# Rolling the second mixture of experts into hardware loops, with two slot buffers in place of three

## The chip, the cores and the metric

The kernel runs on one core of one Trainium2 chip. The metric is the device time of one execution in microseconds (us); lower is better. The engines are PE (TensorE: matmuls and transposes, PEld is its weight load), DVE (VectorE), ACT (ScalarE), POOL (GpSimd) and SP (SyncE, which here issues nearly all DMAs). PE's clock has two levels, 1.2 and 2.4 GHz; a profile shows the granted one as 0.50 or 1.00.

## What is computed

Two layers over x of shape (2, 1024, 128), each `x = x + s * silu(g)`, where s is an attention branch and g a mixture of experts, both on the layer norm of x. Layer 0 is causal softmax attention with 16 heads and 8 experts with top 2. Layer 1 is a cumulative-phase mixer and 8 experts with a capacity of 64 rows in each of 8 groups, so 512 slots per expert:

```
dispatch, combine = _gating_top2(logits, C)
expert_inputs = einsum('GSEC,GSM->EGCM', dispatch, x)
layer_w0 = einsum('EGCM,EMH->EGCH', expert_inputs, w0_kernel)     # M = 128, H = 688
layer_w1 = einsum('EGCM,EMH->EGCH', expert_inputs, w1_kernel)
hidden = gelu(layer_w0, approximate=True) * layer_w1
expert_outputs = einsum('EGCH,EHM->EGCM', hidden, wo_kernel)
out = einsum('EGCM,GSEC->GSM', expert_outputs, combine)
```

## The kernel before

All five engines have programs of their own, written out by hand, and meet at semaphores in the table `Z` and a few lists beside it. Each engine works strictly in the order in which its program is written; nothing reorders it.

The change concerns the experts of layer 1. GpSimd first scatters every token row (128 values, its gate weight and its destination) into a table of slots in DRAM, `xs[1]`, 512 rows per expert. For each expert e:

- SP loads the weights into one of two sets of buffers, `ew[e % 2]` (`load_expert`: w0 and w1 of 128 x 688, wo in two pieces, L363 to L366), once the down-projection of expert e - 2 has counted up `ew_free`. It loads the 512 slot rows into `xb1` (`load_slots`, L370), which has three buffers.
- PE transposes the four tiles of slots (`turn_in1`, L1322) into PSUM, ACT copies them to `xT1` (`x_copy1`, L567). In six chunks of 115 or 114 columns PE multiplies by w0 and w1 (`up1`, L1332 and L1335), ACT takes the gelu (`gelu1`, L573), DVE the product (`hidden1`, L984). 24 matmuls go back down (`down1`, L1344), DVE scales by the gate (`result1`, L992) and counts up `y1_done`, and GpSimd scatters the rows of results (L434).

PE's order sets the interleaving: chunks 0 and 1 of expert e, then `down1` of expert e - 1, then chunks 2 to 5 of e, then the transposes for e + 1. Before expert 2, PE also does the column sums of the mixer's layer norm (L1363) and transposes them (L1370); these stand behind the transposes for expert 2.

In SP's program the three first slot loads come together. After that, in the turn for expert e, the slots of e are issued first, once `y1_done` has reached e - 2, and then the weights of e, once `ew_free` has reached e - 1. So behind the weights of e come the slots of e + 1.

The first block of experts (layer 0, 40 blocks of 128 rows) is built of hardware loops (`Fori`) on all five engines already; PE's loop there has 8 blocks in its body (L1225 and L1228 up, L1212 and L1237 transposes, L1246 down), and SP loads one block of slots per step (L344).

Of the kernel before, what the change touches and what calls it, by code (L numbers as in the profile page):

```python
# [7 lines left out]
ALU = mybir.AluOpType  # L8
# [6 lines left out]
P = 128  # L15
# [7 lines left out]
E = 8  # L23
# [77 lines left out]
def build(nc, x, WQ, WK, WV, WO, gate, w1, w2, w3, WomT, b_om, log_scale, gamma, beta, W1T, b1, W2T, b2,  # L101
# [10 lines left out]
    with ExitStack() as ctx:  # L112
# [87 lines left out]
        yb1 = region(6144 + 12 * ROW, 8 * ROW).rearrange("p (s m c) -> p s m c", s=2, m=4)  # L200
        xT1 = region(6144 + 20 * ROW, 1024).rearrange("p (s c) -> p s c", s=2)
        assert 6144 + 20 * ROW + 1024 <= 10240
        sums = shared[:, 0:1024].rearrange("p (a t) -> p a t", a=2)
        vecs = sb("vecs", [P, 16])

# [58 lines left out]
        def _(sp):  # L264
# [92 lines left out]
                sp.dma_start(yb[:, tiles, :], ys[0][T + c * S:T + (c + 1) * S, :].rearrange("(n p) d -> p n d", p=P)).then_inc(ld_y[c], 16)  # L357


            def load_expert(e):  # L360
                s = e % 2
                for w, k in enumerate((w0k, w1k)):
                    sp.dma_start(ew[s][w], k[e, :, :]).then_inc(w_in[s], 16)  # L363
                sp.dma_start(ew[s][2][0:115, 0:4, :],
                             wok[e, 0:460, :].rearrange("(k p) m -> p k m", p=115)).then_inc(w_in[s], 16)
                sp.dma_start(ew[s][2][0:114, 4:6, :],  # L366
                             wok[e, 460:H1, :].rearrange("(k p) m -> p k m", p=114)).then_inc(w_in[s], 16)
# [27 lines left out]
        @block.gpsimd  # L395
        def _(pool):
            pool.memset(parts_k[:, 3, :], 0.0).then_inc(Z["k_zero"], 1)
            pool.memset(V, 1.0).then_inc(Z["v_ones"], 1)
            pool.memset(mpart[:, :, :], -BIG).then_inc(Z["mem_set"], 1)
            pool.memset(MP, 0.0).then_inc(Z["mem_set"], 1)  # L400

            for s in range(3):
                pool.wait_ge(Z["mem_set"], 2 + s)
                pool.memset(QK[96:99, s, :, 1, :], 1.0).then_inc(Z["mem_set"], 1)

            def scatter_rows(l):
# [24 lines left out]
            for e in range(E):  # L431
                pool.wait_ge(Z["y1_done"], e + 1)
                for m in range(4):
                    pool.indirect_dma_start(  # L434
                        ys[1], bass.IndirectOffsetOnAxis(ap=yb1[:, e % 2, m, ID_META:ROW].bitcast(I32), axis=0),
                        yb1[:, e % 2, m, 0:D], None).then_inc(y1_out[e % 2], 16)


        @block.scalar
        def _(act):  # L440
# [146 lines left out]
                act.wait_ge(Z["sum_ps"], a + 1)  # L587
                act.copy(sums[:, a, :], psO[:, 512 * a:512 * a + 512]).then_inc(Z["sum_sb"], 1)
            sqrt_of(3)
            for e in range(2, E):  # L590
                for k in range(HT):
                    gelu1(e, k)
                if e < E - 1:
                    x_copy1((e + 1) % 2, e + 1)

            for c in range(4):
                act.wait_ge(Z["rb_ps"], c + 1)
# [12 lines left out]
        def _(dve):  # L610
# [376 lines left out]
            def result1(s, e, uses):  # L987
                dve.wait_ge(Z["ew_free"], e + 1)
                if not isinstance(uses, int) or uses:
                    dve.wait_ge(y1_out[s], 64 * uses)  # L990
                for m in range(4):
                    dve.tensor_scalar(yb1[:, s, m, 0:D], psM[:, 1, P * m:P * m + P], xb1[:, e % 3, m, W_META:ID_META], None, ALU.mult)  # L992
                dve.tensor_copy(yb1[:, s, :, ID_META:ROW].bitcast(I32), xb1[:, e % 3, :, ID_META:ROW].bitcast(I32)).then_inc(Z["y1_done"], 1)  # L993

            turned_tokens()
            summed(0, tmpA)
# [17 lines left out]
            for e in range(3, E):  # L1014
                for k in range(HT):
                    hidden1(e % 2, e, k)
                    if k == 1:
                        result1((e - 1) % 2, e - 1, (e - 1) // 2)
            result1(1, E - 1, E // 2 - 1)


# [31 lines left out]
        def _(pe):  # L1053
# [260 lines left out]
            pe.wait_ge(Z["om_done"], 4)  # L1314


            def turn_in1(e):
                pe.wait_ge(e1_in[e % 3], 16 * (e // 3 + 1))
                if not isinstance(e, int) or e >= 1:
                    pe.wait_ge(Z["a1_sb"], e)  # L1320
                for m in range(4):
                    ins = pe.transpose(psM[:, 0, P * m:P * m + P], xb1[:, e % 3, m, 0:D], ident)  # L1322
                ins.then_inc(Z["a1_ps"], 1)

            def up1(s, e, k, uses):
# [22 lines left out]
            turn_in1(0)  # L1348
            for k in range(HT):
                up1(0, 0, k, 1)  # L1350
            turn_in1(1)
            for k in range(HT):
                up1(1, 1, k, 1)
                if k == 1:
                    down1(0, 0)
            turn_in1(2)

            pe.wait_ge(Z["wg_done"], 1)
            for a, src in enumerate(([ctxT[:, c, :] for c in range(4)], [tmpA, tmpB, cosT, sinT])):
# [9 lines left out]
                for n in range(4):  # L1369
                    ins = pe.transpose(psO[:, 512 * a + P * n:512 * a + P * n + P], sums[:, a, P * n:P * n + P], ident)  # L1370
            ins.then_inc(Z["st_ps"], 1)
            for e in range(2, E):
                for k in range(HT):
                    up1(e % 2, e, k, e // 2 + 1)
                    if k == 1:
                        down1((e - 1) % 2, e - 1)
                if e < E - 1:
                    turn_in1(e + 1)
            down1(1, E - 1)


# [91 lines left out]
```

## Time and profile before

| | |
|---|---|
| three runs | 892.75, 897.44, 898.27 us |
| median | 897.44 us |
| profiled execution | 892.75 us, with a span of 890.9 us |
| PE busy | 72% of the span |
| mean granted PE clock of the span | 0.864 |

The span runs from the first to the last instruction of the profiled execution; all times in rows are us from its start. A time in a row is followed by a duration. Engines wait for each other all the time, and idle time of an engine that is not the bottleneck costs nothing. The name "arena" covers one big buffer in which nearly all tiles lie, and "banks" all of PSUM, so lines and not names tell what an instruction does.

### The profile page before, as it was taken

To read this page: it belongs to the slowest core of one execution; us is meant where nothing else is said; L and a number is where in the kernel's file an instruction comes from. 1 tells how busy PE (TensorE), PEld (TensorE's weight loads), DVE (VectorE), ACT (ScalarE), POOL (GpSimd) and SP (SyncE) were. 2 spreads that over 40 slices of the span, in tenths; PEclk is the share of its full clock that TensorE was granted. 3 is DMA by queue.
4 is the path that set the end of the run, shared out by engine and by line. 5 is a ranking of instruction groups with operands and counts; after the bars stand their busy time and mean duration, and the time that the engine had idled before them with its cause. 6 is when DMAs were issued, how large, how long until landed. Compare 5 with 4: busy or idle time off the path is not lost.

```text
span 890.9 us, 12048 instructions
## 1 busy us (share of the span) xinstructions
PE 645.6 (72%) x4072; PEld 344.3 (39%) x4073; DVE 446.0 (50%) x1009; ACT 331.1 (37%) x651; POOL 165.9 (19%) x147
## 2 busy tenths in 40 slices
PE   0809169999999899851879999922400699999996
PEld 0503023444434444310446666621200255655644
DVE  6509258786877867700013333326778444233325
ACT  0600044656656656611544444423020253222123
POOL 7000000000000000175003333310388011122120
PEclk9955579999999999965889999966555799999999
DMA  2244295101102010011321111061010122233031
GB/s 74 83 165 156 84 301 186 61 22 63 45 30 72 23 53 2 8 52 38 93 71 43 42 42 42 29 170 29 21 36 30 45 73 72 72 110 93 13 106 48
DMA packets 54074, 62.31 MB, mean 70 GB/s; under 512 B 6568, under 2 KB 37160, under 8 KB 53896
## 3 DMA queue, kind: packets, MB, share of 16 engines
q1 hardware_dynamic: 49672, 52.67, 19.1%
q0 software_dynamic: 4352, 8.99, 3.0%
q8 instruction: 30, 0.49, 0.2%
q14 instruction: 20, 0.16, 0.1%
HBM read 47.74 MB, written 20.59 MB: 77 GB/s over the span
## 4 chain that ended last, share of the span: by engine, by line
PE 46%; SPq 15%; DMA 15%; DVE 9%; POOL 5%; issue 4%; another core or an unknown queue 3%; ACT 2%; DVEq 0%; ACTq 0%; POOLq 0%
SPq L296 9%; DMA arena<-k_parts 7%; PE banks L1174 5%; POOL slots L412 5%; PE banks L1344 5%; PE banks L1246 4%; PE banks L1225 4%; PE banks L1228 4%; DMA arena<-in_L_ffn_wo_kernel_dram 4%; PE banks L1123 3%; PE banks L1395 3%; PE banks L1139 3%; PE banks L1332 3%; PE banks L1335 3%
## 5 line engine op out<-in xcount | busy, mean ns | idle before, releaser
L749 DVE TENSOR_REDUCE mpart<-banks 128x1 f32<-128x512 f32 (+3 forms) x384 | 187.6, 551 | 97.5 <-PE banks L1139 76.5
L483 ACT ACTIVATE arena<-banks 128x512 f32<-128x512 f32 (+3 forms) x384 | 165.6, 496 | 142.9 <-PE banks L1126 111.4
L1123 PE MATMUL banks<-arena 99*128 99x512 bf16 (+3 forms) x384 | 124.7, 340 | 56.6 <-DMA arena<-arena 24.5
L1139 PE MATMUL banks<-arena 96*128 96x512 bf16 (+3 forms) x384 | 129.7, 354 | 36.9 <-DMA arena<-k_parts 29.7
L412 POOL DMA_INDIRECT slots<-rows_a,posn x32 | 38.0, 1186 | 416.2 <-DVE posn L726 358.1
L1123 PEld LDWEIGHTS banks<-arena 99*128 99x128 bf16 x384 | 37.5, 99 | 128.8 <-ACT arena L483 56.6
L1174 PE MATMUL banks<-arena 128*9 128x512 f32 (+3 forms) x768 | 78.5, 513 | 0.7 <-ACT arena L483 0.4
L1139 PEld LDWEIGHTS banks<-arena 96*128 96x128 bf16 x384 | 38.0, 100 | 100.2 <-DVE mpart L749 38.1
L798 DVE TENSOR_TENSOR arena<-banks,arena 128x512 f32<-128x512 f32 x40 | 27.7, 692 | 86.6 <-PE banks L1228 86.6
L984 DVE TENSOR_TENSOR arena<-banks,arena 115x512 f32<-115x512 f32 (+1 forms) x48 | 32.9, 691 | 61.8 <-PE banks L1335 43.5
L423 POOL DMA_INDIRECT results<-arena x40 | 38.3, 957 | 132.4 <-DVE arena L808 132.4
L573 ACT ACTIVATE arena<-banks 115x512 f32<-115x512 f32 (+1 forms) x48 | 28.5, 597 | 83.8 <-PE banks L1332 82.6
L1142 PE MATMUL banks<-bc 128*128 128x128 bf16 x256 | 58.6, 232 | 0.0
L1126 PE MATMUL banks<-bc 128*128 128x128 bf16 x256 | 57.2, 225 | 0.0
L434 POOL DMA_INDIRECT results<-arena x32 | 32.4, 1013 | 128.0 <-DVE arena L993 120.6
L1332 PE MATMUL banks<-arena 128*115 128x512 f32 (+1 forms) x96 | 50.7, 610 | 5.5 <-DMA arena<-in_L_ffn_wo_kernel_dram 4.0
L1335 PE MATMUL banks<-arena 128*115 128x512 f32 (+1 forms) x96 | 49.9, 602 | 0.0
L1344 PEld LDWEIGHTS banks<-arena 115*128 115x128 f32 (+1 forms) x384 | 44.1, 191 | 5.1 <-issue 3.4
L1344 PE MATMUL banks<-arena 115*128 115x128 f32 (+1 forms) x384 | 44.3, 275 | 0.8 <-DVE arena L984 0.8
L1055 PE MATMUL banks<-C,rows_a 128*128 128x128 f32 x32 | 6.7, 369 | 51.9 <-DVE rows_a L622 51.9
L1246 PEld LDWEIGHTS banks<-arena 128*128 128x128 f32 x320 | 39.0, 192 | 13.1 <-issue 13.1
L1246 PE MATMUL banks<-arena 128*128 x320 | 42.5, 276 | 1.6 <-ACT arena L520 1.6
(223 smaller groups left out, 857.8 us busy)
## 6 DMA issues: line engine op xcount, KB each, us to landing
arena<-q_parts SPq DMA_DIRECT2D x96, 64.0 KB
arena<-k_parts SPq DMA_DIRECT2D x32, 192.0 KB
arena<-in_L_ffn_w_kernel_dram SPq DMA_DIRECT2D x16, 344.0 KB
arena<-in_L_ffn_experts_w_dram SPq DMA_DIRECT2D x2, 2048.0 KB, 16.4
arena<-results SPq DMA_DIRECT2D x8, 512.0 KB, 6.1
slots<-in_pad_rows_dram SPq DMA_DIRECT2D x1, 2600.0 KB, 15.7
arena<-slots SPq DMA_DIRECT2D x40, 65.0 KB
slots<-in_pad_rows_dram SPq DMA_DIRECT2D x1, 2080.0 KB, 21.6
```

Of the source, the lines that this page charges most:

```text
L296: sp.dma_start(QK[32 * q:32 * q + 32, slot, j, 0, :], bass.AP(qscr.tensor, q * P * T + h * DK * T + b * S, [[0, 4], [T, DK], [1, S]])).the ...
L412: pool.indirect_dma_start(xs[l], bass.IndirectOffsetOnAxis(ap=posn[:, a, n:n + 1], axis=0), rows[a][:, n, :], None).then_inc(Z["scattered" ...
L483: act.activation(Pr[:, r % 2, j, 512 * half:512 * half + n], ring_e[e % 3][:, 0:n], ACT.Exp, scale=SCALE).then_inc(Z["e_free"], 1)
L749: dve.tensor_reduce(mpart[:, j * QT + i, half:half + 1], ps[:, 0:n], AX_X, ALU.max).then_inc(Z["m_free"], 1)
L1123: ins = pe.matmul(ring_e[e % 3][:, 0:n], QK[0:99, slot, j, 1, P * kt:P * kt + P], QK[0:99, slot, j, 0, q:q + n], start=True, stop=half > 0)
L1139: ins = pe.matmul(ps[:, 0:n], QK[0:96, slot, j, 0, P * i:P * i + P], QK[0:96, slot, j, 1, 512 * half:512 * half + n], start=True, stop=not ...
L1142: ins = pe.matmul(ps[:, n - P:n], ident_b, upper_b, start=False, stop=True)
L1174: ins = pe.matmul(psO[32 * j:32 * j + DK + 1, q0:q1], V[:, QT * b + kt, HG * hq + j, :], Pr[:, r % 2, j, q0 - P * kt:q1 - P * kt], start=( ...
L1246: ins = pe.matmul(psO[:, 512:512 + D], hT0[:, c % 2, P * k:P * k + P], w2_sb[:, bass.ds(e * 512 + k * P, P)], start=(k == 0), stop=(k == 3))
L1332: pe.matmul(psE[0:hn, k % 2, 0:512], ew[s][0][:, h0:h0 + hn], xT1[:, s, :], start=True, stop=True).then_inc(Z["g1_ps"], 1)
L1335: pe.matmul(psE[0:hn, k % 2, 512:1024], ew[s][1][:, h0:h0 + hn], xT1[:, s, :], start=True, stop=True).then_inc(Z["u1_ps"], 1)
L1344: ins = pe.matmul(psM[:, 1, P * m:P * m + P], hT1[0:hn, s, k, P * m:P * m + P], ew[s][2][0:hn, k, :], start=(k == 0), stop=(k == HT - 1))
```

## The change

The loop over the experts of layer 1 becomes a hardware loop on every engine: on SP over experts 2 to 7, on GpSimd over 0 to 7, on PE and ACT over 2 to 5, on DVE over 3 to 6, each with two experts in the body and the remainder written out. Since buffers now alternate with the body's two halves, `xb1` has two buffers in place of three. Only experts 0 and 1 have their slots loaded ahead. In SP's loop the weights of an expert come first and its own slots after them, behind a wait for `y1_done` of the expert two before.

```diff
-        xb1 = region(6144, 12 * ROW).rearrange("p (s m c) -> p s m c", s=3, m=4)
+        xb1 = region(6144, 8 * ROW).rearrange("p (s m c) -> p s m c", s=2, m=4)
...
-        e1_in = [sem(f"e1_in{i}") for i in range(3)]
+        e1_in = [sem(f"e1_in{i}") for i in range(2)]
...
-            def load_expert(e):
-                s = e % 2
+            def load_expert(s, e):
+                first = bass.ds(e, 1)
...
-            def load_slots(e):
-                sp.dma_start(xb1[:, e % 3, :, :],
-                             xs[1][e * 4 * P:(e + 1) * 4 * P, :].rearrange("(m p) c -> p m c", p=P)).then_inc(e1_in[e % 3], 16)
-            load_expert(0)
-            load_expert(1)
+            def load_slots(s, e):
+                sp.dma_start(xb1[:, s, :, :],
+                             xs[1][bass.ds(e * 4 * P, 4 * P), :].rearrange("(m p) c -> p m c", p=P)).then_inc(e1_in[s], 16)
+            load_expert(0, 0)
+            load_expert(1, 1)
             sp.wait_ge(Z["scattered"], 16 * 4 * NT)
-            for e in range(3):
-                load_slots(e)
-            for e in range(2, E):
-                if e >= 3:
-                    sp.wait_ge(Z["y1_done"], e - 2)
-                    load_slots(e)
-                sp.wait_ge(Z["ew_free"], e - 1)
-                load_expert(e)
+            load_slots(0, 0)
+            load_slots(1, 1)
+            with sp.Fori(0, E // 2 - 1) as i:
+                for s in range(2):
+                    sp.wait_ge(Z["ew_free"], 2 * i + s + 1)
+                    load_expert(s, 2 * i + s + 2)
+                    sp.wait_ge(Z["y1_done"], 2 * i + s + 1)
+                    load_slots(s, 2 * i + s + 2)
...
-            for e in range(2, E):
+            with act.Fori(0, E // 2 - 2) as i:
+                for s in range(2):
+                    for k in range(HT):
+                        gelu1(2 * i + s + 2, k)
+                    x_copy1(1 - s, 2 * i + s + 3)
+            for e in range(E - 2, E):
...
-            turn_in1(2)
+            turn_in1(0, 2, 2)
...
-            for e in range(2, E):
+            with pe.Fori(0, E // 2 - 2) as i:
+                for s in range(2):
+                    for k in range(HT):
+                        up1(s, 2 * i + s + 2, k, i + 2)
+                        if k == 1:
+                            down1(1 - s, 2 * i + s + 1)
+                    turn_in1(1 - s, 2 * i + s + 3, i + 2 + s)
+            for e in range(E - 2, E):
                 for k in range(HT):
-                    up1(e % 2, e, k, e // 2 + 1)
+                    up1(e % 2, e, k, E // 2)
```

SP's order before, from the first slot loads on: the last two of the three, then the turn of expert 2 (four weight DMAs) and, behind it, the slots of expert 3 and the first weights of expert 3 (L363 and L364, L366: weights; L370: slots).

```order
L370 DMA arena<-slots 128x4x130 x2
L363 DMA arena<-in_L_ffn_w_kernel_dram 128x688 [waits ew_free]
L363 DMA arena<-in_L_ffn_w_kernel_dram 128x688
L364 DMA arena<-in_L_ffn_wo_kernel_dram 115x4x128
L366 DMA arena<-in_L_ffn_wo_kernel_dram 114x2x128
L370 DMA arena<-slots 128x4x130 [waits y1_done]
L363 DMA arena<-in_L_ffn_w_kernel_dram 128x688 [waits ew_free]
```

The same place after the change, one half of the loop's body: the weights of an expert, then the slots of that same expert. An ISA row is a register instruction.

```order
L370 DMA arena<-slots 128x4x130
L377 UNCONDITIONAL_BRANCH
L377 ISA
L363 ISA [waits ew_free]
L363 DMA arena<-in_L_ffn_w_kernel_dram 128x688 x2
L364 DMA arena<-in_L_ffn_wo_kernel_dram 115x4x128
L366 ISA
L366 DMA arena<-in_L_ffn_wo_kernel_dram 114x2x128
L370 ISA [waits y1_done]
L370 DMA arena<-slots 128x4x130
```

The kinds and their order are the same; what moved is which expert's slots the L370 row fetches, and one of the loads ahead of the loop is gone.

PE's order before, where expert 2 turns into expert 3: the last chunk of `up1`, the transposes of the slots (L1322, which wait for the slots on `e1_in0`), then the first chunk of the next expert, which waits for the weights (`w_in1`) and for ACT's copy (`a1_sb`).

```order
L1332 MATMUL banks<-arena 114x512 [waits act1_done]
L1335 MATMUL banks<-arena 114x512 [waits hid1_done]
L1322 MATMUL banks<-C,arena 128x128 [waits a1_sb,e1_in0]
L1322 MATMUL banks<-C,arena 128x128 x3
L1332 MATMUL banks<-arena 115x512 [waits act1_done,a1_sb,w_in1]
L1335 MATMUL banks<-arena 115x512 [waits hid1_done]
```

The same place after it, in the loop's body (L1344 and L1347 are what L1332 and L1335 were, L1334 what L1322 was):

```order
L1344 MATMUL banks<-arena 114x512 [waits act1_done]
L1347 MATMUL banks<-arena 114x512 [waits hid1_done]
L1330 REGISTER_ALU
L1334 MATMUL banks<-C,arena 128x128 [waits a1_sb,e1_in1]
L1334 MATMUL banks<-C,arena 128x128 x3
L1341 REGISTER_ALU [waits w_in1]
L1343 ISA [waits a1_sb]
L1344 MATMUL banks<-arena 115x512 [waits act1_done]
L1347 MATMUL banks<-arena 115x512 [waits hid1_done]
```

Nothing changed place here; register instructions stand between, and the waits for weights and copy are taken by them.

ACT's order after the change, at the start of its loop: the load of the gelu's table stands inside the body, so it runs in each of the two turns; before, it stood once ahead of expert 2.

```order
L592 UNCONDITIONAL_BRANCH
L592 ISA
L574 REGISTER_ALU [waits g1_ps]
L575 ACT_TABLE_LOAD
L575 ACTIVATE arena<-banks 115x512 [waits hid1_done]
L572 REGISTER_ALU
L575 ACTIVATE arena<-banks 115x512 [waits hid1_done,g1_ps]
```

What moved is the table load alone; the activations keep their order.

## Rows read from the trace of the kernel before

**Rows 1.** The page: busy time of each engine; PE's tenths in 40 slices.

```profile
PE 645.6 (72%) x4072; PEld 344.3 (39%) x4073; DVE 446.0 (50%) x1009; ACT 331.1 (37%) x651; POOL 165.9 (19%) x147
PE   0809169999999899851879999922400699999996
```

**Rows 2.** The chain that ended last, experts 3 and 7: start, us, engine, line.

```profile
747.11 6.99 DMA arena<-in_L_ffn_wo_kernel_dram
754.14 1.11 PE banks L1332 x2
...
822.58 1.08 PE banks L1332 x2
```

**Rows 3.** Timeline, 784 to 806 us; in brackets the idle time before.

```profile
791.87 5.52 PE L1344 MATMUL banks<-arena 115*128 115x128 f32 x48
...
799.51 2.19 SPq L370 DMA_DIRECT2D arena<-slots  x1
...
804.10 0.60 PE L1322 MATMUL banks<-C,arena 128*128 128x128 f32 x4
...
804.73 0.59 ACT L567 COPY arena<-banks 128x512 f32<-128x512 f32 x1 [0.70 <-PE banks L1322]
...
805.50 0.69 PE L1332 MATMUL banks<-arena 128*115 128x512 f32 x1 [0.81 <-DMA arena<-in_L_ffn_wo_kernel_dram]
```

**Rows 4.** Timeline of SP: weight issues for experts 2, 3, 6 and 7.

```profile
721.40 0.83 SPq L363 DMA_DIRECT2D arena<-in_L_ffn_w_kernel_dram  x2
...
745.87 0.82 SPq L363 DMA_DIRECT2D arena<-in_L_ffn_w_kernel_dram  x2
...
797.42 0.82 SPq L363 DMA_DIRECT2D arena<-in_L_ffn_w_kernel_dram  x2
...
814.58 0.82 SPq L363 DMA_DIRECT2D arena<-in_L_ffn_w_kernel_dram  x2
```

**Rows 5.** SP's DMA queue, 805.0 to 805.5, then 805.5 to 806.0: packets, MB, share.

```profile
q1 hardware_dynamic: 97, 0.05, 33.8%
...
q1 hardware_dynamic: 34, 0.02, 10.9%
```

**Rows 6.** Timeline from 692 us: the first load of slots and its use.

```profile
693.94 1.49 SPq L370 DMA_DIRECT2D arena<-slots  x3
...
696.92 1.09 PE L1322 MATMUL banks<-C,arena 128*128 128x128 f32 x4 [51.78 <-DMA arena<-slots]
...
698.77 2.03 PE L1332 MATMUL banks<-arena 128*115 128x512 f32 x2 [0.77 <-ACT arena L567]
```

**Rows 7.** Timeline near expert 2's transposes; SP's DMA queue, 729.0 to 729.5.

```profile
728.08 0.60 PE L1322 MATMUL banks<-C,arena 128*128 128x128 f32 x4
...
728.61 7.07 PE L1363 MATMUL banks<-arena,ones_d 128*32 128x512 f32 x64
...
q1 hardware_dynamic: 59, 0.03, 19.7%
```

**Rows 8.** Instructions on the slots, first block: duration ns min/median/max, first and last start.

```profile
L344 SPq DMA_DIRECT2D arena<-slots x40: 332/333/436, 449.1 to 561.0; - x40
```

**Rows 9.** Timeline of PE in the first expert block, eight blocks apart.

```profile
519.63 1.02 PE L1225 MATMUL banks<-arena 128*128 x2
...
544.90 1.02 PE L1225 MATMUL banks<-arena 128*128 x2
```

**Rows 10.** Line L573: table loads, duration ns, first and last start.

```profile
L573 ACT ACT_TABLE_LOAD  x2: 1283/1283/1283, 698.6 to 738.2; - x2
```

**Rows 11.** Stretches: busy us of the engines; last the granted clock, DMA share, GB/s.

```profile
364.50:368.00 3.50, 1.52 (x13) 0.33 (x12) 3.10 (x9) 1.09 (x3) 0.00 (x0) 1.00 0.00 0
368.00:371.40 3.40, 3.40 (x23) 1.23 (x21) 2.94 (x19) 1.47 (x4) 0.00 (x0) 0.51 0.04 11
...
580.00:583.00 3.00, 1.75 (x13) 1.53 (x14) 0.41 (x2) 0.90 (x2) 1.13 (x2) 1.00 0.09 26
...
740.00:790.00 50.00, 47.48 (x226) 29.57 (x225) 18.48 (x47) 12.42 (x22) 11.50 (x12) 1.00 0.33 96
```

More of the change, by code:

```diff
@@ L357, in _ @@
                 sp.dma_start(yb[:, tiles, :], ys[0][T + c * S:T + (c + 1) * S, :].rearrange("(n p) d -> p n d", p=P)).then_inc(ld_y[c], 16)
-            def load_expert(e):
-                s = e % 2
+            def load_expert(s, e):
+                first = bass.ds(e, 1)
                 for w, k in enumerate((w0k, w1k)):
-                    sp.dma_start(ew[s][w], k[e, :, :]).then_inc(w_in[s], 16)
+                    sp.dma_start(ew[s][w], k[first, :, :].rearrange("e m h -> m (e h)")).then_inc(w_in[s], 16)
@@ L364, in load_expert @@
                 sp.dma_start(ew[s][2][0:115, 0:4, :],
-                             wok[e, 0:460, :].rearrange("(k p) m -> p k m", p=115)).then_inc(w_in[s], 16)
+                             wok[first, 0:460, :].rearrange("e (k p) m -> p (e k) m", p=115)).then_inc(w_in[s], 16)
                 sp.dma_start(ew[s][2][0:114, 4:6, :],
-                             wok[e, 460:H1, :].rearrange("(k p) m -> p k m", p=114)).then_inc(w_in[s], 16)
-            def load_slots(e):
-                sp.dma_start(xb1[:, e % 3, :, :],
-                             xs[1][e * 4 * P:(e + 1) * 4 * P, :].rearrange("(m p) c -> p m c", p=P)).then_inc(e1_in[e % 3], 16)
@@ L372, in _ @@
-            load_expert(0)
-            load_expert(1)
-            sp.wait_ge(Z["scattered"], 16 * 4 * NT)
-            for e in range(3):
-                load_slots(e)
-            for e in range(2, E):
-                if e >= 3:
-                    sp.wait_ge(Z["y1_done"], e - 2)
-                    load_slots(e)
-                sp.wait_ge(Z["ew_free"], e - 1)
-                load_expert(e)
+                             wok[first, 460:H1, :].rearrange("e (k p) m -> p (e k) m", p=114)).then_inc(w_in[s], 16)
@@ L430, in _ @@
             scatter_rows(1)
[L431 to L436, printed above, removed]
+            with pool.Fori(0, E // 2) as i:
+                for s in range(2):
+                    pool.wait_ge(Z["y1_done"], 2 * i + s + 1)
+                    pool.nop(nofuse=True)
+                    for m in range(4):
+                        pool.indirect_dma_start(
+                            ys[1], bass.IndirectOffsetOnAxis(ap=yb1[:, s, m, ID_META:ROW].bitcast(I32), axis=0),
+                            yb1[:, s, m, 0:D], None).then_inc(y1_out[s], 16)
         @block.scalar
@@ L593, in _ @@
                 if e < E - 1:
-                    x_copy1((e + 1) % 2, e + 1)
+                    x_copy1(1, E - 1)
             for c in range(4):
@@ L991, in result1 @@
                 for m in range(4):
-                    dve.tensor_scalar(yb1[:, s, m, 0:D], psM[:, 1, P * m:P * m + P], xb1[:, e % 3, m, W_META:ID_META], None, ALU.mult)
-                dve.tensor_copy(yb1[:, s, :, ID_META:ROW].bitcast(I32), xb1[:, e % 3, :, ID_META:ROW].bitcast(I32)).then_inc(Z["y1_done"], 1)
+                    dve.tensor_scalar(yb1[:, s, m, 0:D], psM[:, 1, P * m:P * m + P], xb1[:, s, m, W_META:ID_META], None, ALU.mult)
+                dve.tensor_copy(yb1[:, s, :, ID_META:ROW].bitcast(I32), xb1[:, s, :, ID_META:ROW].bitcast(I32)).then_inc(Z["y1_done"], 1)
             turned_tokens()
@@ L1013, in _ @@
                     result1(1, 1, 0)
[L1014 to L1018, printed above, removed]
+            with dve.Fori(0, E // 2 - 2) as i:
+                for s in range(2):
+                    for k in range(HT):
+                        hidden1(1 - s, 2 * i + s + 3, k)
+                        if k == 1:
+                            result1(s, 2 * i + s + 2, i + 1)
+            for k in range(HT):
+                hidden1(1, E - 1, k)
+                if k == 1:
+                    result1(0, E - 2, E // 2 - 1)
             result1(1, E - 1, E // 2 - 1)
@@ L1314, in _, with turn_in1 @@
             pe.wait_ge(Z["om_done"], 4)
-            def turn_in1(e):
-                pe.wait_ge(e1_in[e % 3], 16 * (e // 3 + 1))
+            def turn_in1(s, e, uses):
+                pe.wait_ge(e1_in[s], 16 * uses)
                 if not isinstance(e, int) or e >= 1:
@@ L1346, in down1 @@
                 ins.then_inc(Z["ew_free"], 1)
-            turn_in1(0)
+            turn_in1(0, 0, 1)
             for k in range(HT):
                 up1(0, 0, k, 1)
-            turn_in1(1)
+            turn_in1(1, 1, 1)
             for k in range(HT):
@@ L1371, in _ @@
             ins.then_inc(Z["st_ps"], 1)
-            for e in range(2, E):
+            with pe.Fori(0, E // 2 - 2) as i:
+                for s in range(2):
+                    for k in range(HT):
+                        up1(s, 2 * i + s + 2, k, i + 2)
+                        if k == 1:
+                            down1(1 - s, 2 * i + s + 1)
+                    turn_in1(1 - s, 2 * i + s + 3, i + 2 + s)
+            for e in range(E - 2, E):
                 for k in range(HT):
-                    up1(e % 2, e, k, e // 2 + 1)
+                    up1(e % 2, e, k, E // 2)
                     if k == 1:
@@ L1377, in _ @@
                 if e < E - 1:
-                    turn_in1(e + 1)
+                    turn_in1(1, E - 1, E // 2)
             down1(1, E - 1)
```

8 lines of the change are left out of this document (4 added, 4 removed).

## The prediction, written before the changed kernel was run

> **What bounds the kernel now.** I read the page's busy shares first [rows 1]: PE is busy for 72% of the span, everything else for half or less, and from slice 33 on, where the second expert block and the last matmuls stand, PE is at 9 tenths or more (6 in the last slice). Then the chain that ended last, over the eight experts of layer 1 [rows 2]. It names transfers of weights of up to 7.0 us, but that is how a chain is followed back, not time in which PE stood still: the timeline of one expert [rows 3] shows PE at work without a break until 804.1, then on four transposes (L1322) until 804.7, and then idle for 0.81 us. In that gap ScalarE copies the transposed slots (L567, 804.73 to 805.32), and PE goes on at 805.50. So from expert 3 on the period is PE work plus one short gap: of the five issues of an expert's weights, each right behind the end of a down-projection, the first is at 745.87, the fourth at 797.42 and the last at 814.58 [rows 4]; the first matmuls with these weights are at 754.14, 805.50 and 822.58 [rows 2, 3]. From the release of the weight buffer to the first matmul it is 8.27, 8.08 and 8.00 us. I go on with 8.08. Four periods take 68.71 us, 17.2 each, of which some 9.1 lie between first matmul and next release.
>
> Two things end at nearly the same time there: the copy, and the weights. PE's idle 0.81 us is put down to the last weight transfer, and 0.18 us after the end of the copy is also what PE needs after a copy. Both have no slack. What does have slack is the transfer of the slots: those fetched at 799.51 [rows 3] are for the expert after next, so their landing time bounds nothing.
>
> **What the change does to the loads.** With two buffers in place of three, the slots that SP fetches behind the weights of expert e are those of e itself, not of e + 1. SP's order and its waits stay: release of the weight buffer, four weight DMAs, then y1_done, then the slots. Nothing moves forward in time, but the same transfer is now wanted by the transposes at the end of expert e - 1, at 804.10 on this expert's clock. When does it land? Its issue takes SP 2.19 us from 799.51 [rows 3], against 1.49 for three such issues at the start [rows 6], so it stands in a queue behind the weights. The packets of SP's queue [rows 5] are 97 in 805.0 to 805.5 and 34 in 805.5 to 806.0; none after. PE had all its weights at 805.50, so those last 34 are slots, and their semaphore is complete after them. I take 806.2, that is 8.8 us after the release at 797.42; the ends of this estimate are 8.1 (the weights' own) and 9.1 us (0.5 us after the last packets). The first expert of this kind shows the same: release 721.40 [rows 4], the queue's last packets (59) between 729.0 and 729.5 [rows 7], so a landing near 729.8, 8.4 us.
>
> **From landing to the first matmul.** Today transposes that start at 804.10 give a first matmul at 805.50: 1.40 us at full clock. At half clock, from a standing start, it was 696.92 to 698.77, 1.85 us [rows 6]. I take 1.5 with the pick-up of the semaphore, so the first matmul comes 8.8 + 1.5 = 10.3 us after release in place of 8.08: **+2.2 us**.
>
> **Register instructions.** The rolled loops put register arithmetic ahead of waits and DMAs. On SP, a DMA from a register address took 0.333 us in the first expert block [rows 8], beside 0.41 for each fixed DMA of weights here [rows 4]: no dearer, but two or three small instructions stand before the slots' issue. I take +0.3 us on their landing; bounds: 0 (the slots queue behind the weights anyway) and 0.6. On PE two register instructions stand between the copy's wait and the first matmul inside the loop: +0.15 us, bounds 0 and 0.4. Together +0.45 us: **+2.65 us for each of experts 3 to 7, 13.3 us**. Everywhere else PE runs ahead of what it waits for, and the row that says what a loop costs there is the first expert block, which is rolled already on all five engines: from 519.63 to 544.90 PE does eight blocks, one turn of its loop with the back edge, in 3.16 us each, and idles nowhere [rows 9]. So I cost the loops of DVE, ACT and GpSimd, and the back edges, at nothing; a PE loop that had no such cover would show it as gaps between L1332 and L1335.
>
> ACT gets one table load more: the load now stands inside its loop and so runs twice there, 1.28 us each [rows 10]. The added one delays gelu(4, 0). PE needs that only at the third chunk of expert 4, behind the 5.5 us of a down-projection [rows 3]: nothing. If the down-projection did not lie between, it would cost 1.3 us once. GpSimd's scatter of results waits for the same y1_done as before and feeds only the last loads; PE has 35 us of work after it: nothing.
>
> **Expert 2** is different. Its slots, loaded ahead today with those of 0 and 1, are now issued at the time of 723.32 and land near 729.8 + 0.3. turn_in1(0, 2, 2) stands on PE ahead of 7.07 us of column sums (L1363), and today its transposes start at 728.08 [rows 7]. PE is in order, so the sums, the sqrt chain behind them and the first matmul of expert 2 wait too: 730.2 - 728.08 = **+2.1 us**. One load less at the start brings nothing: PE waits for the first of the three.
>
> So waits and registers give 13.3 + 2.1 = 15.4 us.
>
> **The clock.** After the change PE stands from 804.3 to the new first matmul near 808.1, with 0.6 us of transposes in it: some 3.8 us. Today's 1.4 us from transposes to matmul never cost the clock: 1.00 from 740 to 790 [rows 11], where three of them lie. Longer lulls did: between 364.5 and 368.0 PE was busy for 1.52 of 3.5 us (1.83 us idle in one piece), and 368.0 to 371.4 was granted 0.51, the level of 1.2 GHz; Against it: 580 to 583, busy for 1.75 of 3 us, kept 1.00 [rows 11]. The new lull is emptier than either. At the lower level a pair of L1332 took 2.03 us [rows 6] and at the upper 1.11 [rows 2], so a stretch like that one of 3.4 us costs up to 1.7 us where PE is at work throughout, and nearer 0.9 where it begins in the lull. I take a fall behind nearly every expert at 1.2 us, five times: **+6 us**; bounds 0 and 9.
>
> The likeliest sum is 15.4 + 6 = 21.4 us. The profiled execution took 892.75 (span 890.9); it was the fastest of three, the others were 897.44 and 898.27. On its own time the sum gives 914.1, on the median 918.8. I take **918**. What a measurement can tell from no change is about 1%, here 906.4 and 888.5.
>
> **Rivals.** (1) The slots land late, but the clock holds: 15.4 us, 912.8 on the median. For it speaks the stretch 580 to 583; against it that the new lull holds only transposes. 0.24.
>
> (2) Not slower. The slots' packets may mix with the weights' and be complete before PE turns to them. It decides at a landing 6.7 us after release (804.10); then only register instructions remain, under 1 us, as the weights are just in time. For it: a lone load of slots took 3.0 us from issue at 693.94 to its use at 696.92 [rows 6], though it had no weights ahead of it; from 799.51 that gives 802.5. Against: the 34 packets after 805.5. Time: 897 to 899. 0.08. The Trainium skill, "DMA: Bandwidth & Descriptors", section "Queues, rings and completion order", says that completion is not first in, first out per issuing engine, so a later transfer may be complete before an earlier one; the weights' end at 805.5 before the slots' shows order kept here, at least for these. The same page's "Rules for kernel authors" says to issue a DMA early and wait on it late; that speaks against this change, and the trace agrees with the third buffer doing just that.
>
> (3) The loops cost more than their cover: if every register DMA of SP costs 0.2 us more and PE's entry into its loop stalls, another 1 us for each of six experts and 2 once: 926. 0.06.
>
> (4) Faster: the slots of two experts instead of three at the start and fewer instructions to fetch relieve the queues, and the weights, which are just in time, come earlier. It can gain no more than the 0.8 us gap, less the copy, per expert: under 4 us, 893. 0.02.
>
> My forecast keeps 0.60. **Range** 908 to 926: it takes in the forecast with the bounds of the landing and the clock, rival 1, and the edge of rival 3. Slower by over 1%: 0.60 + 0.24 + 0.06 = 0.90. Rivals 2 and 4 share the rest; neither reaches 888.5 by its own price, so within 1% has 0.09 and faster 0.01.
>
> **What would show it.** In the profile after, PE's wait before the transposes (L1334 there) is put down to the DMA of the slots, five times some 2 to 2.5 us and once about 2; the first matmul comes 10.5 to 11 us after SP's weight issue, the period is 19.8 us or, with the clock, about 21; the granted clock drops in several slices of 33 to 38. Wrong would be: no wait there (rival 2), gaps inside the chunks (rival 3), clock at 1.00 throughout (rival 1). Up to 690 us nothing may move.

## The result and the profile after

| | before | after |
|---|---|---|
| median | 896.78 us | 919.49 us |
| lowest and highest of 4 runs each | 892.75, 898.27 | 914.70, 926.10 |
| ratio, 95% interval | | 1.0253 (1.0210 to 1.0297) |

The change costs 22.7 us. The forecast was 918.

One thing must be said before the profile after is read. Its span is 887.1 us, less than that of before, while the four runs of the table had spans of 912.6 us and more. The difference doesn't lie in the changed part. In every other profile shown here, ScalarE stands still for 19 to 30 us in the attention of layer 0, and PE with it for most of that, while GpSimd scatters rows; in this one execution they do not. The same stretch, 384 to 420 us, in the views by stretch, first before, then after (PE's busy time is the first number behind the length; the granted clock is the third from the end):

```profile
384.00:420.00 36.00, 8.23 (x36) 2.42 (x36) 1.10 (x4) 3.46 (x8) 23.93 (x25) 0.56 0.15 48
```

```profile
384.00:420.00 36.00, 25.89 (x201) 13.63 (x199) 2.19 (x8) 18.44 (x44) 24.89 (x26) 0.92 0.45 131
```

So I compare from the first load of slots of layer 1 to the end of the span. Before, that is 693.94 [rows 6] to 890.9, 196.96 us. After, SP's timeline has that load, and the issues of weights (L363) and slots (L370) behind it, here:

```profile
664.80 0.95 SPq L370 DMA_DIRECT2D arena<-slots  x2
692.37 0.84 SPq L363 DMA_DIRECT2D arena<-in_L_ffn_w_kernel_dram  x2
...
719.17 0.83 SPq L363 DMA_DIRECT2D arena<-in_L_ffn_w_kernel_dram  x2
721.25 1.91 SPq L370 DMA_DIRECT2D arena<-slots  x1
741.40 0.83 SPq L363 DMA_DIRECT2D arena<-in_L_ffn_w_kernel_dram  x2
...
762.37 0.83 SPq L363 DMA_DIRECT2D arena<-in_L_ffn_w_kernel_dram  x2
...
807.01 0.83 SPq L363 DMA_DIRECT2D arena<-in_L_ffn_w_kernel_dram  x2
```

664.80 to 887.1 is 222.3 us: **25.3 us more, all of it in the eight experts of layer 1.** Four periods, 719.17 to 807.01, take 87.84 us, 21.96 each; before it was 17.18 [rows 4].

One of these turns in full, from the timeline after, 764 to 786 us (compare [rows 3]):

```profile
764.46 2.17 SPq L370 DMA_DIRECT2D arena<-slots  x1
...
768.03 1.02 PE L1347 MATMUL banks<-arena 128*114 128x512 f32 x2
...
771.69 0.66 PE L1334 MATMUL banks<-C,arena 128*128 128x128 f32 x4 [2.63 <-DMA arena<-slots]
772.38 0.59 ACT L569 COPY arena<-banks 128x512 f32<-128x512 f32 x1 [3.55 <-PE banks L1334]
...
773.10 2.05 PE L1344 MATMUL banks<-arena 128*115 128x512 f32 x2 [0.75 <-ACT arena L569]
...
774.93 1.92 PE L1347 MATMUL banks<-arena 128*115 128x512 f32 x2
...
776.64 1.91 PE L1344 MATMUL banks<-arena 128*115 128x512 f32 x2
...
779.64 5.52 PE L1356 MATMUL banks<-arena 115*128 115x128 f32 x48
...
785.34 0.83 SPq L363 DMA_DIRECT2D arena<-in_L_ffn_w_kernel_dram  x2
```

Three things are to be seen. PE is through with expert 4's last chunk at 769.05 and stands for 2.63 us until the slots of expert 5 are there. The copy and the gap behind it are as before. And then the first three pairs of matmuls take 1.9 to 2.05 us in place of 1.02 to 1.1: they run at the lower clock. SP's queue delivers its last packets just ahead of 771.69; the queue view, 770.5 to 771.0 and 771.0 to 771.5:

```profile
q1 hardware_dynamic: 58, 0.03, 19.8%
```

```profile
q1 hardware_dynamic: 10, 0.00, 3.0%
```

PE's waits after, 690 to 830 us (total us, times, longest). Before, PE waits for slots once only, for the very first ones [rows 6]; after, that first wait lies ahead of this window:

```profile
PE banks L1334 <- DMA arena<-slots: 13.6, 6, 2.7
PE banks L1344 <- ACT arena L569: 2.3, 3, 0.8
PE banks L1344 <- issue: 1.4, 2, 0.7
```

And the clock, in stretches after (third number from the end), against 1.00 from 740 to 790 before [rows 11]. The first three lie each behind one of the waits, the fourth behind the third:

```profile
728.00:734.80 6.80, 6.04 (x10) 2.46 (x10) 0.69 (x1) 1.18 (x2) 0.00 (x0) 0.50 0.00 0
751.90:755.30 3.40, 3.40 (x5) 1.27 (x4) 0.20 (x1) 1.88 (x2) 0.00 (x0) 0.50 0.00 0
772.40:779.20 6.80, 6.11 (x7) 2.35 (x8) 0.69 (x1) 1.76 (x3) 0.00 (x0) 0.50 0.00 0
...
779.20:785.20 6.00, 6.00 (x51) 5.74 (x50) 0.69 (x1) 0.00 (x0) 0.00 (x0) 1.00 0.00 0
```

On the page after, PE's row and that of its clock show it as a string of eights where [rows 1] has PE at nine tenths:

```profile
PE 651.5 (73%) x4072; PEld 347.3 (39%) x4073; DVE 446.4 (50%) x1009; ACT 332.4 (37%) x652; POOL 165.0 (19%) x147
...
PE   0809169999999889885999999024008888888996
...
PEclk9955579999999999998899999566558998888998
```

PE is busy for longer than before (651.5 against 645.6 us, and 655.8 in the other profile of this kernel, experiment 9) with the same 4072 instructions: a busy share that stays high hides a slow clock.

### The profile page after: what moved, and what is told of

It reads as the page before. It is cut to its first block, busy times and chain, and to the rows that moved or that the text cites. A ratio compares the mean times of both kernels' runs of the same rounds, so it can differ in the third digit from the quotient of the medians.

```text
span 887.1 us, 12227 instructions
## 1 busy us (share of the span) xinstructions
PE 651.5 (73%) x4072; PEld 347.3 (39%) x4073; DVE 446.4 (50%) x1009; ACT 332.4 (37%) x652; POOL 165.0 (19%) x147
## 4 chain that ended last, share of the span: by engine, by line
PE 44%; DMA 16%; SPq 14%; DVE 10%; POOL 9%; issue 5%; ACT 1%; DVEq 0%; POOLq 0%; ACTq 0%
SPq L296 9%; POOL slots L412 9%; DMA arena<-k_parts 7%; DMA arena<-slots 5%; PE banks L1356 5%; PE banks L1237 4%; PE banks L1258 4%; PE banks L1240 4%; PE banks L1186 3%; PE banks L1344 3%; PE banks L1414 3%; PE banks L1151 3%; PE banks L1347 3%; PE banks L1135 2%; DVE mpart L756 2%
## 5 line engine op out<-in xcount | busy, mean ns | idle before, releaser
L1135 PE MATMUL banks<-arena 99*128 99x512 bf16 (+3 forms) x384 | 122.4, 334 | 32.1 <-DMA arena<-arena 25.0
L1186 PE MATMUL banks<-arena 128*9 128x512 f32 (+3 forms) x768 | 75.1, 494 | 0.7 <-ACT arena L485 0.4
L1344 PE MATMUL banks<-arena 128*115 128x512 f32 (+1 forms) x96 | 57.0, 679 | 5.2 <-ACT arena L569 3.0
L1334 PE MATMUL banks<-C,arena 128*128 128x128 f32 x32 | 6.0, 316 | 67.2 <-DMA arena<-slots 67.2
L1347 PE MATMUL banks<-arena 128*115 128x512 f32 (+1 forms) x96 | 54.4, 651 | 0.0
```

Source lines behind the costliest of these rows:

```text
L1135: ins = pe.matmul(ring_e[e % 3][:, 0:n], QK[0:99, slot, j, 1, P * kt:P * kt + P], QK[0:99, slot, j, 0, q:q + n], start=True, stop=half > 0)
L1186: ins = pe.matmul(psO[32 * j:32 * j + DK + 1, q0:q1], V[:, QT * b + kt, HG * hq + j, :], Pr[:, r % 2, j, q0 - P * kt:q1 - P * kt], start=( ...
L1344: pe.matmul(psE[0:hn, k % 2, 0:512], ew[s][0][:, h0:h0 + hn], xT1[:, s, :], start=True, stop=True).then_inc(Z["g1_ps"], 1)
L1347: pe.matmul(psE[0:hn, k % 2, 512:1024], ew[s][1][:, h0:h0 + hn], xT1[:, s, :], start=True, stop=True).then_inc(Z["u1_ps"], 1)
```

## The experiments

Each kernel was timed beside the kernel before on the same chip; "release" is SP's first issue of weights (L363) for an expert. Experiments 1 to 4 and their expectations came first, 5 to 8 followed from them, 9 to 11 closed what was left of the clock.

**1. Two buffers, nothing rolled.** The kernel before, all its loops unrolled as they were, with two slot buffers and SP's order of the changed kernel:

```diff
-            for e in range(3):
+            for e in range(2):
                 load_slots(e)
             for e in range(2, E):
-                if e >= 3:
-                    sp.wait_ge(Z["y1_done"], e - 2)
-                    load_slots(e)
                 sp.wait_ge(Z["ew_free"], e - 1)
                 load_expert(e)
+                sp.wait_ge(Z["y1_done"], e - 1)
+                load_slots(e)
```

> Nothing is rolled; only the number of slot buffers (two) and SP's order (weights of e, then slots of e) are those of the changed kernel. Theory A (the late slots are everything, the rolled loops cost about nothing): 917 to 920, as the changed kernel. Rival (the loops and register instructions carry a part): 0.45 us for each of six experts less, 916.8 or below; if they carried most of it, near 900.

Measured: 919.37 us (919.06 to 919.79) against 894.20, ratio 1.0262 (1.0212 to 1.0313); the changed kernel's was 1.0253. PE's waits, 725 to 875 us:

```profile
PE banks L1321 <- DMA arena<-slots: 14.1, 6, 3.3
```

The loops have no share in the loss that could be measured; two buffers, with the order of loads that came with them, have it all.

**2, 10, 11. Matmuls in the gap.** The changed kernel, with three, two or one matmul whose result nobody uses (128x128 by 128x512) put ahead of each wait for slots from expert 3 on. They are no part of the computation, and the slots come no earlier; only the clock should notice:

```diff
+                for _ in range(busy):
+                    pe.matmul(psO[:, 0:512], ident, ctxT[:, 0, 0:512], start=True, stop=True)
                 pe.wait_ge(e1_in[s], 16 * uses)
```

> The changed kernel, and ahead of each wait for slots from expert 3 on PE does three matmuls of 128x128 by 128x512 whose result nobody reads, some 2.6 us at full clock, within the 2.8 us in which it would stand. Theory A (the clock falls because PE stands in that lull, and costs 6 to 11 us in all): the granted clock stays at 1.00 from expert 3 to 7 and the time is 909 to 913. Rival (the clock falls for another reason, or its cost is hidden in the waits): the time stays at 917 to 921.

> As e2 with two filler matmuls (1.7 us) in place of three. In e2 PE went from its last filler straight to the transposes, so three fillers may have been longer than the wait they cover. Theory A (they were, and 1.7 us still keep the clock): PE waits 0.3 to 0.9 us for the slots, the clock stays at 1.00, and the time is 0.5 to 2 us below e2: 909.5 to 911. Rival (the rest of the lull is enough to lower the clock): 914 or more with stretches at 0.50.

> As e2 with one filler (0.86 us): PE stands some 1.5 us ahead of the transposes and 0.8 after them. Theory A (the emptier the lull, the more often the clock falls): some falls, 911 to 917, between e10 and the changed kernel. Rival (any filler suffices): as e10.

Measured:

| | median us (range) | before | ratio (95%) |
|---|---|---|---|
| three | 911.45 (908.93 to 915.50) | 894.20 | 1.0166 (1.0113 to 1.0219) |
| two | 910.32 (906.54 to 911.14) | 894.67 | 1.0157 (1.0120 to 1.0194) |
| one | 911.86 (910.32 to 919.79) | 894.67 | 1.0178 (1.0147 to 1.0209) |

**PE does more work, and the kernel is 8 to 9 us faster.** With three, the timeline shows that the fillers (L1333) fill the gap and the transposes follow with no wait:

```profile
782.47 2.74 PE L1333 MATMUL banks<-arena,C 128*128 128x512 f32 x6
785.04 0.60 PE L1338 MATMUL banks<-C,arena 128*128 128x128 f32 x4
786.41 1.11 PE L1348 MATMUL banks<-arena 128*115 128x512 f32 x2 [0.77 <-ACT arena L569]
```

With two, a rest of the wait stays, and the clock holds nevertheless. Four of the five turns with fillers wait 0.57 to 1.80 us, more than the 0.3 to 0.9 expected, and one does not wait; the longest wait in this view, 2.0 us, is that of expert 2, which has no fillers. PE's waits, 720 to 870, then the stretch 756 to 865:

```profile
PE banks L1338 <- DMA arena<-slots: 6.4, 5, 2.0
```

```profile
756.00:865.00 109.00, 99.99 (x457) 60.32 (x456) 29.96 (x62) 23.56 (x39) 20.26 (x22) 1.00 0.23 66
```

So the kernel with two fillers is the changed one without its clock losses: 15.65 us over the kernel before. With one filler the clock falls behind some of the waits and not behind others (0.94 over the same stretch), and its runs come in two groups, 910.3 to 913 and 918.5 to 919.8. The profiled run was of the slower group (918.5 us), so the groups may be runs in which the clock fell and runs in which it held; only one profile of this kernel was taken, and that is not shown.

**3. Slots ahead of the weights.** The changed kernel with SP's two pairs of lines exchanged:

```diff
-                    sp.wait_ge(Z["ew_free"], 2 * i + s + 1)
-                    load_expert(s, 2 * i + s + 2)
                     sp.wait_ge(Z["y1_done"], 2 * i + s + 1)
                     load_slots(s, 2 * i + s + 2)
+                    sp.wait_ge(Z["ew_free"], 2 * i + s + 1)
+                    load_expert(s, 2 * i + s + 2)
```

> The changed kernel with SP's two steps swapped: wait for y1_done, slots of e, then the four weight DMAs of e. Theory A (the queue behind the weights is what makes the slots late): the slots land some 4 to 5 us after release and PE no longer waits for them, but the weights start 1.3 us later and have 260 KB ahead of them, so they land near 10.5 us after release and take over as the bound: 912 to 920, with the wait put down to the weights. Rival (the slots are late because their wait for y1_done is late): the wait for slots stays and the time grows above 921.

Measured: 922.44 us (919.90 to 925.49), 1.0309 (1.0252 to 1.0367). The time is above the expected 912 to 920 and would fit the rival, but the wait does not: PE no longer waits for slots, as theory A said, and the wait for weights is longer than theory A had it, 3.4 to 4.4 us each time. PE's waits, 700 to 875:

```profile
PE banks L1344 <- DMA arena<-in_L_ffn_wo_kernel_dram: 19.5, 5, 4.4
```

`y1_done` comes after `ew_free`: in experiment 4, where only w0 and w1 are issued ahead of the slots, SP still has to wait for it in each of its six turns, and issues the slots 1.23 to 1.34 us after w0. SP's waits there:

```profile
SPq L374 <- DVE arena L1007: 1.6, 6, 0.3
```

Here the weights wait for it as well. In the changed kernel SP has no such wait from 700 to 830 us, so a late `y1_done` is not what makes its slots late. The two transfers together are too long for the time between release and need, whichever goes first.

**4. The output weights last.** But not all of it is needed at once: the down-projection that reads `wo` stands two chunks later. The changed kernel, with `wo` behind the slots and on a semaphore of its own, which `down1` waits for; the first chunk waits for w0 and w1 alone:

```diff
                     sp.wait_ge(Z["ew_free"], 2 * i + s + 1)
                     load_expert(s, 2 * i + s + 2)
                     sp.wait_ge(Z["y1_done"], 2 * i + s + 1)
                     load_slots(s, 2 * i + s + 2)
+                    load_wo(s, 2 * i + s + 2)
...
-                    pe.wait_ge(w_in[s], 64 * uses)
+                    pe.wait_ge(w_in[s], 32 * uses)
...
-            def down1(s, e):
+            def down1(s, e, uses):
+                pe.wait_ge(wo_in[s], 32 * uses)
```

> The changed kernel, rolled and with two buffers, but SP issues w0 and w1, then the slots, then the two pieces of wo; the first chunk waits for w0 and w1 alone and the down-projection for wo. Theory A (only the place of the slots in the queue matters): slots land before PE turns to them (6.7 us after release), the first chunk comes 8.1 to 8.3 us after release again, the clock holds, and the time is that of the kernel before, 895 to 900. Rival (two buffers or the rolled loops cost by themselves): 905 or more.

Measured: 894.09 us (890.61 to 902.59, 10 runs) against 894.20, ratio 1.0003 (0.9968 to 1.0037). Rolled, with two buffers, and as fast as before. Its timeline:

```profile
765.61 0.83 SPq L364 DMA_DIRECT2D arena<-in_L_ffn_w_kernel_dram  x2
...
766.95 0.38 SPq L374 DMA_DIRECT2D arena<-slots  x1
...
772.13 0.60 PE L1341 MATMUL banks<-C,arena 128*128 128x128 f32 x4
...
772.77 0.59 ACT L576 COPY arena<-banks 128x512 f32<-128x512 f32 x1 [0.70 <-PE banks L1341]
773.50 1.11 PE L1351 MATMUL banks<-arena 128*115 128x512 f32 x2 [0.77 <-ACT arena L576]
...
782.72 0.83 SPq L364 DMA_DIRECT2D arena<-in_L_ffn_w_kernel_dram  x2
```

The slots are issued 1.34 us after the release (2.09 in the changed kernel), the issue itself takes 0.38 us in place of 2.17, and they are there before PE asks. The 0.77 us that PE still stands is put down to the copy, no longer to the weights. The period is 17.11 us, against 17.15 unrolled (780.27 to 797.42 before). Two things changed at once here, the place of `wo` in the queue and what the first chunk waits for; one without the other was not run.

**5. Transposes ahead of the last chunk**, on top of 4 (`turn_in1` and `x_copy1` moved ahead of chunk 5 of the expert before), so that chunk 5 covers the copy:

```diff
                     for k in range(HT):
+                        if k == HT - 1:
+                            turn_in1(1 - s, 2 * i + s + 3, i + 2 + s)
                         up1(s, 2 * i + s + 2, k, i + 2)
                         if k == 1:
                             down1(1 - s, 2 * i + s + 1, i + 1 + s)
-                    turn_in1(1 - s, 2 * i + s + 3, i + 2 + s)
```

> As e6, but the transposes stand ahead of the whole last chunk, 5.0 us after release, and ScalarE copies before that chunk's gelu. Theory A (slots behind w0 and w1 land near 5.5 us): PE waits about 0.5 us for them in place of 0.77 for the copy, 892 to 895, a little worse than e6. Rival (they land before 5.0): as e6, 889 to 892; if they land after 6.0 it is slower than e4, 896 or more.

Measured: 893.46 us (890.39 to 898.32) against 894.83, 0.9997 (0.9973 to 1.0022). PE's waits, 720 to 870:

```profile
PE banks L1342 <- DMA arena<-slots: 2.7, 4, 1.2
```

The copy is covered, but the slots are wanted 1.7 us earlier and are late again.

**6. Transposes between the two matmuls of the last chunk**, on top of 4, one matmul pair later:

```diff
                 pe.matmul(psE[0:hn, k % 2, 0:512], ew[s][0][:, h0:h0 + hn], xT1[:, s, :], start=True, stop=True).then_inc(Z["g1_ps"], 1)
+                if between:
+                    turn_in1(*between)
```

> The rolled kernel with the loads split as in e4, and from expert 3 on the transposes of the next slots stand between the two matmuls of the last chunk, so that PE has 0.86 us of work while ScalarE copies. Theory A (after e4 the copy alone bounds the 0.8 us gap, the weights land with room): the gap falls from 0.77 to under 0.1 us, five times, 3.5 us less than e4: 889 to 893. Rival (the slots land later than 5.9 us after release, or the first two weights later than 7.3): the gap moves ahead of the transposes or stays, 893 to 897.

Measured: **889.77 us** (886.21 to 891.49) against 894.83, ratio 0.9944 (0.9925 to 0.9964). In four of its five turns the transposes have matmuls on both sides and no gap, as here:

```profile
768.38 1.02 PE L1351 MATMUL banks<-arena 128*114 128x512 f32 x2
769.24 0.60 PE L1341 MATMUL banks<-C,arena 128*128 128x128 f32 x4
769.67 1.02 PE L1356 MATMUL banks<-arena 128*114 128x512 f32 x2
770.66 1.11 PE L1351 MATMUL banks<-arena 128*115 128x512 f32 x2
```

In the fifth turn, that of expert 5's slots, they came too late; PE's waits, 720 to 870:

```profile
PE banks L1341 <- DMA arena<-slots: 1.0, 1, 1.0
```

So the slots have next to no slack at this place. The rolled kernel with two buffers now beats both kernels, by 5.1 us on the one before.

**8. Early transposes in the kernel before**, as in 5, nothing else: it tests the claim that weights and copy end together there.

> The kernel before with only the transposes ahead of the last chunk; the first chunk still waits for all four weight DMAs. My reading of before (copy and last weight end within 0.15 us of each other, neither has slack): the gap stays near 0.7 us, put down to the DMA of wo, 893 to 897, no change. Rival (the copy alone bounded the gap): 4 us less, 889 to 892.

Measured: 894.82 us (891.22 to 901.57) against 894.83, ratio 1.0010 (0.9987 to 1.0033). PE's waits, 720 to 870:

```profile
PE banks L1332 <- DMA arena<-in_L_ffn_wo_kernel_dram: 4.8, 5, 1.4
```

The copy is out of the way and the weights alone hold the gap open.

**7. Three buffers, `wo` on its own semaphore, early transposes**, in the kernel before: both bounds removed.

```diff
-                             wok[e, 0:460, :].rearrange("(k p) m -> p k m", p=115)).then_inc(w_in[s], 16)
+                             wok[e, 0:460, :].rearrange("(k p) m -> p k m", p=115)).then_inc(wo_in[s], 16)
...
-                    pe.wait_ge(w_in[s], 64 * uses)
+                    pe.wait_ge(w_in[s], 32 * uses)
...
+                    if k == HT - 1 and e < E - 1:
+                        turn_in1(e + 1)
```

> The kernel before, unrolled and with three slot buffers, with wo on a semaphore of its own and the transposes ahead of the last chunk (slots are there long before). Theory A (copy and last weight were the two bounds of the 0.8 us gap, and both are now covered): 0.8 us less five times, 889 to 892. Rival (another wait lies right behind): no change, 893 to 896.

Measured: 888.82 us (886.63 to 890.48), 0.9948 (0.9929 to 0.9967), and PE waits for no transfer from 720 to 870. Over experiment 6, with two buffers, that is 0.95 us less, inside both intervals; the one late load of experiment 6 would account for it.

**9. The changed kernel once more**, unaltered, because of the missing stall.

> The changed kernel once more, unaltered, since its first profiled execution (span 887.1) is 25 us or more below every timed one. Theory A (that execution lacks a stall of some 26 us of ScalarE and PE at 385 to 420 us, which the profile of before and the timed executions have): span 912 to 924, the first load of slots near 694, the stall present. Rival (the rolled kernel is that fast in its first part whenever it is profiled): span near 887 again and the first slots near 665.

Measured: 914.05 us in one run, span 912.2. The stall is back; from its timeline:

```profile
690.92 0.95 SPq L370 DMA_DIRECT2D arena<-slots  x2
...
745.52 0.83 SPq L363 DMA_DIRECT2D arena<-in_L_ffn_w_kernel_dram  x2
...
830.76 0.83 SPq L363 DMA_DIRECT2D arena<-in_L_ffn_w_kernel_dram  x2
```

From the first slots to the end it is 221.3 us, 24.3 more than before (25.3 in the profile after). So the part that changed behaves alike with and without the stall, and the first profile may be read for it.

## Why the forecast came out, and where it did not

**Which wait, and why: right.** Slots of e behind weights of e, wanted at the end of e - 1. Five waits of 1.9 to 2.7 us and one of 2.1 for expert 2, put down to the slots, as the forecast named them; experiment 1, which has them with nothing rolled, has the whole loss. The rival of no loss leaned on a load of slots that was in use 3.0 us after its issue; it called that a lone load, but the row holds three, with no weights ahead. Behind the weights it is 6.4 to 7.2 us from the issue of the slots to the transposes.

**Its size: right to some tenths.** The forecast had 8.8 us to the landing, the first matmul 10.75 us after release with the registers, 2.65 us more than before. In the profile after, the transposes start 8.62 to 9.40 us after release (771.69 - 762.37 = 9.32 in the turn shown) and the first matmul comes 10.05 to 10.78 us after it, 10.46 in the mean: 2.38 more than the 8.08 of before. With two fillers, where no clock interferes, a period is 19.94 us, 2.76 more. The forecast's 2.65 lies between them, and its 15.4 us for waits and registers stands against 15.65 measured in experiment 10.

**Expert 2: right.** The column sums begin 36.95 us after the first load of slots (701.75 - 664.80), before 34.67 (728.61 - 693.94, [rows 6, 7]): 2.3 us against 2.1. PE's timeline after:

```profile
701.16 0.66 PE L1334 MATMUL banks<-C,arena 128*128 128x128 f32 x4 [2.12 <-DMA arena<-slots]
701.75 7.07 PE L1375 MATMUL banks<-arena,ones_d 128*32 128x512 f32 x64
```

**Registers and loops: too dear by a little.** I had +0.3 us on the slots' landing and +0.15 on PE. For experts 3 to 7 SP issues the slots 2.08 to 2.43 us after the weights, 2.18 in the mean, where the five issues before took 1.92 to 2.09, 1.96 in the mean: 0.2. PE's gap behind the copy is 0.75 to 0.77 us inside the loop and 0.72 in the turns that are written out behind it: 0.04. In experiment 4 (17.11 us against 17.15) nothing of it shows. Where no gap is left to hide it a little may be left: a turn without a wait takes 16.3 us in experiment 6, rolled, and 16.1 in 7, unrolled, though the two differ in more than the loops. The rival of dear loops is out.

**Table load: right.** It runs once more, where said, at expert 4, and PE has its down-projection to do. ScalarE's timeline after:

```profile
753.18 1.28 ACT L575 ACT_TABLE_LOAD   x1 [1.88 <-PE banks L1344]
754.47 0.60 ACT L575 ACTIVATE arena<-banks 115x512 f32<-115x512 f32 x1
```

**The clock: the term that was mis-sized.** I took 1.2 us five times, 6 us, within 0 to 9. Of the profile's 25.3 us, the later first matmuls of experts 3 to 7 take 11.9 (five times 2.38), expert 2 takes 2.3, and 11.1 are left, nearly all at the lower clock. From the first matmul to the next release it took 12.24 us in the turn shown (785.34 - 773.10), 10.9 in the mildest of four, and 9.1 before. By the medians it is less: 25.2 us over before in experiment 1 against 15.65 in experiment 10, 9.5 us; 22.7 against 15.65 for the changed kernel, 7. So 7 to 11, not 6. The forecast took one low stretch of 3.4 us behind each wait, at 1.2 us, a price between one begun in the lull and one with PE at work throughout. The trace shows a single such stretch behind three of the five waits. Two of them began with PE at work again (751.9 to 755.3 is shown) and cost 1.8 us each, the third began in the lull and cost 1.4. Behind the other two waits PE ran at the lower clock from the transposes or the copy until 6.8 us later, with some 6 us of work in it, and these cost 2.7 and 3.2 us. (Each cost is the time from the first matmul to the next release, less the 9.1 us of before; in the last turn, to the start of the down-projection.) The price of a microsecond at the lower clock was right; the length of these two stretches, and where the others began, were not foreseen.

**The total** of 21.4 us against 22.7 is near because the waits were sized well and the clock is the smaller term. Part of it is luck: against the profile (25.3) or experiment 1 (25.2 by the medians) the forecast was 4 us short, as the clock's shortfall of 5 was met only by waits taken 1 us too dear. Periods were forecast at 19.8 us or, with the clock, about 21; they are 21.96 in the mean, and 19.94 in experiment 10. That nothing moves ahead of 690 us held in experiment 9 to 3 us and did not in the first profile, for the stall.

**What bounded the kernel before** was read rightly as two things ending together: experiment 8 takes the copy away and gains nothing, 4 takes the last weights away and PE still stands 0.77 us for the copy, 7 takes both and gains 5 us or so (0.52%). The rule of the Trainium skill that spoke against the change ("DMA: Bandwidth & Descriptors", "Rules for kernel authors": issue early, wait late) is borne out by experiment 4: the slots, which are waited for first, are issued 0.75 us earlier and ahead of `wo`, which is waited for later, and the whole loss is gone.

## What to carry to other kernels

Before a buffer is dropped, see what is queued ahead of its transfer and which instruction will then stand first at its semaphore; if the sum is too long, put what is needed last behind it on a semaphore of its own, rather than change the order of whole groups. A lull on PE was paid twice here, once as a wait and once as slow matmuls behind it (some 12 and 11 us over five lulls), so take the wait's price from the trace and add the clock's; two matmuls without use in the lull show what the clock's part is. Small PE work whose result another engine must copy is better placed between two matmuls than at the end of a group, as long as its own input is there by then (experiments 5 and 6).

## What was not expected of the hardware

- Matmuls without use made a kernel faster by 9 us (919.37 in experiment 1 and 919.49 for the changed kernel, 910.32 with two per expert).
- An issue of the same slots takes SP 0.38 us when two weight transfers are queued ahead, and 1.7 to 2.9 us when four are (766.95 in experiment 4 against 764.46 after); with the order of 4 it is the last piece of `wo` that takes 1.4 to 1.8. With no weights queued ahead it took 0.40 us in experiment 3, and 1.49 for three [rows 6]. What an engine has queued seems to hold up its next issue; this was not tested by itself.
- ScalarE's stall of 19 to 30 us between 384 and 428 us was absent in one of the thirteen executions profiled. Its first load of slots came 26 us earlier than in the same kernel's other profile (664.80 against 690.92). ScalarE's wait there is put down to something outside the queues that the profile shows; what it is wasn't tried and stays open.
